# Pair interactions on one core: a third of the folds as accumulating DMAs, one unit in eight by ScalarE and GpSimd, and two groups to a visit of sums

**Trace summary.** One profiled execution on the slowest core, in us unless ns is written; L12 is line 12 of the kernel. 1 busy time (PEld: TensorE's weight loads), 2 busy tenths in 40 slices (PEclk: granted clock), 3 DMA queues, 4 the chain that ended last, 5 costly groups with the idle time before them and its releaser, 6 DMA issues.

```text
span 642.1 us, 7354 instructions
## 1 busy us (share of the span) xinstructions
PE 629.1 (98%) x3152; PEld 209.3 (33%) x3152; DVE 571.0 (89%) x496; ACT 16.1 (3%) x25; POOL 499.6 (78%) x114
## 2 busy tenths in 40 slices
PE   4999999999999999999999999999999999999997
PEld 2233333333333333333333333333333333333332
DVE  2998899989986889989997789998999687999890
ACT  0000000000000000000000000000000000000001
POOL 0978599879993769978996558995999475899670
PEclk9999999999999999999999999999999999999999
DMA  8992600162105240044302342006320505000000
GB/s 339 425 400 101 230 0 1 58 237 99 66 2 213 54 192 1 0 179 149 132 2 72 141 166 80 1 1 230 131 98 1 187 27 181 1 0 2 1 0 34
DMA packets 13424, 67.94 MB, mean 106 GB/s; under 512 B 1616, under 2 KB 1744, under 8 KB 11344
## 3 DMA queue, kind: packets, MB, share of 16 engines
q1 hardware_dynamic: 10368, 56.63, 23.8%
q10 hardware_dynamic: 3024, 10.84, 4.2%
HBM read 65.37 MB, written 2.10 MB: 105 GB/s over the span
## 4 chain that ended last, share of the span: by engine, by line
PE 98%; DMA 1%; ACT 0%; ACTq 0%; issue 0%
PE terms L240 72%; PE sums L251 21%; PE y_ps L272 4%; DMA bias_sb<-in_bias 1%; PE terms L272 0%; ACT y_sb L357 0%; ACT products L357 0%; ACT pair_sums L353 0%; ACTq L362 0%; ACTq L349 0%; ACTq L359 0%; ACTq L356 0%
## 5 line engine op out<-in xcount | busy, mean ns | idle before, releaser
L342 POOL TENSOR_TENSOR folds<-products 128x2048 f32<-128x2048 f32 x110 | 499.4, 4543 | 122.9 <-DVE products L332 117.3
L332 DVE TENSOR_TENSOR products<-terms,quad_x 128x1024 f32<-128x1024 f32 x448 | 515.7, 1217 | 50.5 <-PE terms L240 49.5
L240 PE MATMUL terms<-x_sb,k_sb 64*128 64x512 f32 x1984 | 472.8, 610 | 8.7 <-DMA bias_sb<-in_bias 8.5
L240 PEld LDWEIGHTS terms<-x_sb,k_sb 64*128 64x128 f32 x1984 | 173.8, 187 | 307.1 <-issue 164.0
L251 PE MATMUL sums<-folds,sel_sb 128*32 128x512 f32 x880 | 117.0, 604 | 0.0
L332 DVE TENSOR_TENSOR products<-terms,inner_x 128x1024 f32<-128x1024 f32 x48 | 55.4, 1217 | 5.8 <-PE terms L240 5.8
L251 PEld LDWEIGHTS sums<-folds,sel_sb 128*32 128x32 f32 x880 | 17.4, 107 | 83.2 <-issue 83.2
L272 PE MATMUL y_ps<-pair_sums,wt_sb 128*128 128x512 f32 x56 | 27.8, 618 | 0.7 <-ACT pair_sums L353 0.7
L251 PE MATMUL sums<-products,sel_sb 128*32 128x512 f32 x224 | 26.4, 593 | 0.0
L353 ACT COPY pair_sums<-sums 128x512 f32<-128x512 f32 x16 | 9.4, 585 | 475.9 <-PE sums L251 475.9
L272 PEld LDWEIGHTS y_ps<-pair_sums,wt_sb 128*128 128x128 f32 x56 | 9.5, 189 | 19.2 <-issue 17.6
## 6 DMA issues: line engine op xcount, KB each, us to landing
inner_x<-in_x_in SPq DMA_DIRECT2D x12, 2048.0 KB, 8.2
x_sb<-in_x SPq DMA_DIRECT2D x32, 512.0 KB, 7.7
quad_x<-in_x_quads SPq DMA_DIRECT2D x28, 512.0 KB, 3.3
k_sb<-in_k ACTq DMA_DIRECT2D x1, 1792.0 KB, 36.3
out_y<-y_sb ACTq DMA_DIRECT2D x7, 256.0 KB, 7.6
k_sb<-in_k ACTq DMA_DIRECT2D x1, 1536.0 KB, 29.2
k_sb<-in_k ACTq DMA_DIRECT2D x1, 1280.0 KB, 24.7
k_sb<-in_k ACTq DMA_DIRECT2D x4, 256.0 KB, 16.7
```

The costliest lines, as they stand in the source:

```text
L240: mm = pe.matmul(terms[n % TERM_RING][:, h, :], k_sb[64 * h:64 * h + 64, at:at + 128], x_sb[64 * h:64 * h + 64, x_slot(t, v), pr, :], star ...
L332: nc.vector.tensor_tensor(products[:, (G * t + g) % PRODUCT_RING, i], terms[n % TERM_RING][:, :, :], xi, ALU.mult).then_inc(products_ready, 1)
L342: nc.gpsimd.tensor_tensor(folds[:, f % FOLD_RING], z[:, :, 0, :], z[:, :, 1, :], ALU.add).then_inc(folds_ready, 1)
```

**Timings so far.**

| what | value |
|---|---|
| time, median of 3 runs (range) | 643.44 us (643.27 to 644.15) |
| time of the profiled execution | 644.43 us |
| its span | 642.1 us |
| PE (TensorE matmul) busy | 629.1 us (98%), 3152 instructions |
| DVE (VectorE) busy | 571.0 us (89%), 496 |
| POOL (GpSimd) busy | 499.6 us (78%), 114 |
| ACT (ScalarE) busy | 16.1 us (3%), 25 |
| DMA | 67.94 MB, mean 106 GB/s |
| granted TensorE clock | full in every slice |
| chain that ended last | PE 98%: terms L240 72%, sums L251 21%, y_ps L272 4% |

**Computes.**

```python
# x: (2048, 32, 64)   kernel: (64, 496, 64)   W: (256, 496)   b: (256,)
p = x[:, rows, :]
q = x[:, cols, :]
pij = einsum('bpe,dpe,bpd->bp', p, kernel, q)
y = pij @ W.T + b
```

**Modification.**

- 9 of the 28 quad groups of each tile are folded by an accumulating DMA that GpSimd issues (SBUF to SBUF, 128x2048 fp32), no longer by GpSimd's own add. GpSimd's folds are now in place.
- 16 of the 124 units of each tile (10 in quad groups, 6 in the in groups) are taken out of PSUM by a ScalarE copy into `stage` and multiplied by GpSimd.
- `products` (ring of 3 groups) and `folds` (ring of 4) become `firsts` (even units, ring of 6 groups) and `seconds` (odd units, ring of 3).
- 31 visits of one group a tile become 18 visits: 13 of two groups and 5 of one. y of a tile is computed at four places, all in the next tile.
- The first terms wait for no constants (the wait stands after the first group's terms), the first loads are reordered over the SP and ACT queues, the ring of x has 4 slots in place of 5, and the first in group comes before the groups of quad 3.

```diff
-X_RING = 5
+X_RING = 4
 TERM_RING = 3
-PRODUCT_RING = 3
-FOLD_RING = 4
+FIRST_RING = 6
+SECOND_RING = 3
+STAGE_RING = 2
...
-PHASES = [("quad", 1), ("quad", 2), ("quad", 3), ("in", 0), ("quad", 4), ("in", 1), ("quad", 5), ("quad", 6),
+PHASES = [("quad", 1), ("quad", 2), ("in", 0), ("quad", 3), ("quad", 4), ("in", 1), ("quad", 5), ("quad", 6),
           ("in", 2), ("quad", 7)]
...
-VISITS = sorted((g + (3 if GROUPS[g][0] == "quad" else 1), [g]) for g in range(G))
-
-Y_AT = {5: [(0, 0), (0, 1)], 6: [(0, 2), (0, 3)], 8: [(1, 0), (1, 1)], 11: [(1, 2), (1, 3)]}
+DMA_GROUPS = (2, 6, 9, 13, 16, 19, 22, 26, 29)
+POOL_UNITS = [(g, 0) for g in (0, 4, 7, 10, 14, 17, 20, 24, 27, 30)] + [(g, i) for g in IN_GROUP for i in (0, 2)]
+
+VISITS = [(4, [0, 1]), (6, [3, 2]), (8, [4, 5]), (10, [6, 7]), (11, [8]), (13, [9, 11]), (14, [10]), (17, [12, 13]),
+          (18, [14, 15]), (20, [16, 17]), (23, [18, 19]), (24, [20, 21]), (25, [23]), (26, [22]), (28, [24, 25]),
+          (30, [26, 27]), (31, [28]), (33, [29, 30])]
+
+Y_AT = {34: [(0, 0), (0, 1)], 36: [(0, 2), (0, 3)], 38: [(1, 0), (1, 1)], 40: [(1, 2), (1, 3)]}
...
+        def home(t, g, i):
+
+            at = G * t + g
+            return (firsts[:, at % FIRST_RING], seconds[:, at % SECOND_RING])[i % 2][:, i // 2, :]
+
+        def wait_home(eng, t, g, i):
+
+            before = G * t + g - (FIRST_RING, SECOND_RING)[i % 2]
+            if before >= 0:
+                if i % 2 and how_folded(*divmod(before, G)):
+                    wait_folded(eng, *divmod(before, G))
+                else:
+                    eng.wait_ge(groups_summed, summed(*divmod(before, G)))
...
         @block.sync
...
+            load_k(0)
+            load_x(0, 1, None)
+            load_k(1)
+            load_x(0, 2, None)
+            load_k(2)
+            load_x(0, 0, None)
+            load_in(0, 0, None)
+            load_x(0, 3, None)
...
         @block.tensor
...
-                if n >= TERM_RING:
-                    pe.wait_ge(products_ready, n - TERM_RING + 1)
+                wait_slot(t, g, i)
...
-            pe.wait_ge(consts_landed, 32)
             for t in range(TILES):
                 for g in range(G):
                     wait_inputs(t, g)
                     for i in range(GROUP):
                         unit_terms(t, g, i)
+                    if (t, g) == (0, 0):
+                        pe.wait_ge(consts_landed, 32)
...
         @block.gpsimd
         def _(pool):
-            for f, (t, g) in enumerate(FOLD_ORDER):
-                if f >= FOLD_RING:
-                    pool.wait_ge(groups_summed, summed(*FOLD_ORDER[f - FOLD_RING]))
-                pool.wait_ge(products_ready, N * t + GROUP * (g + 1))
-                z = products[:, (G * t + g) % PRODUCT_RING].rearrange("p (r c) h b -> p r c (h b)", c=2)
-                nc.gpsimd.tensor_tensor(folds[:, f % FOLD_RING], z[:, :, 0, :], z[:, :, 1, :], ALU.add).then_inc(folds_ready, 1)
+            for t in range(TILES):
+                for g in range(G):
+                    for i in range(GROUP):
+                        if by_pool(g, i):
+                            done = units_by(True, t, g, i)
+                            wait_factor(pool, t, g)
+                            wait_home(pool, t, g, i)
+                            pool.wait_ge(staged, done)
+                            nc.gpsimd.tensor_tensor(home(t, g, i).rearrange("p (h b) -> p h b", h=2),
+                                                    stage[:, (done - 1) % STAGE_RING].rearrange("p (h b) -> p h b", h=2),
+                                                    factor(g, i), ALU.mult).then_inc(pool_products_ready, 1)
...
+                    if how_folded(t, g) == "pool":
+                        wait_products(pool, t, g)
+                        nc.gpsimd.tensor_tensor(first, first, second, ALU.add).then_inc(folds_ready, 1)
+                    elif how_folded(t, g) == "dma":
+                        wait_products(pool, t, g)
+                        pool.dma_start(first, second, accum_op=ALU.add
+                                       ).then_inc(dma_folds_landed[FOLDS["dma"].index((t, g)) % 2], 16)
 
         @block.scalar
         def _(act):
...
+            def take_out(t, g, i):
...
+                act.wait_ge(terms_ready, n + 1)
+                nc.scalar.copy(stage[:, (done - 1) % STAGE_RING], terms[n % TERM_RING].rearrange("p h b -> p (h b)")
+                               ).then_inc(staged, 1)
```

More of the change, by code:

```diff
@@ L50, with how_folded, by_pool, units_by @@
 IN_UNITS = list(zip(EVEN_CHUNKS, ODD_CHUNKS))
-VISITS = sorted((g + (3 if GROUPS[g][0] == "quad" else 1), [g]) for g in range(G))
-Y_AT = {5: [(0, 0), (0, 1)], 6: [(0, 2), (0, 3)], 8: [(1, 0), (1, 1)], 11: [(1, 2), (1, 3)]}
+DMA_GROUPS = (2, 6, 9, 13, 16, 19, 22, 26, 29)
[4 more added lines that the diff above has]
+Y_AT = {34: [(0, 0), (0, 1)], 36: [(0, 2), (0, 3)], 38: [(1, 0), (1, 1)], 40: [(1, 2), (1, 3)]}
+SAVES = {10: 0, 18: 1, 26: 2, 33: 3}
+Y_SAVES = {36: 0, 40: 1}
 SUM_ORDER = [g for _, groups in VISITS for g in groups]
 LAST_UNFOLDED = (29, 30)
[L60 to L65, removed]
+def how_folded(t, g):
+    if GROUPS[g][0] == "in" or t == TILES - 1 and g in LAST_UNFOLDED:
+        return None
+    return "dma" if g in DMA_GROUPS else "pool"
+def by_pool(g, i):
+    return (g, i) in POOL_UNITS
+FOLDS = {how: [(t, g) for t in range(TILES) for g in range(G) if how_folded(t, g) == how] for how in ("pool", "dma")}
 def summed(t, g):
     return G * t + SUM_ORDER.index(g) + 1
+def units_by(pool, t, g, i):
+    per = sum(by_pool(h, j) == pool for h in range(G) for j in range(GROUP))
+    return per * t + sum(by_pool(h, j) == pool for h in range(G) for j in range(GROUP) if (h, j) <= (g, i))
 def pair_index(i, j):
@@ L135, in bass_pair_interactions @@
         inner_x = sb("inner_x", [128, GROUP, 2, COLS])
-        products = sb("products", [128, PRODUCT_RING, GROUP, 2, COLS])
-        folds = sb("folds", [128, FOLD_RING, 2, 2 * COLS])
+        firsts = sb("firsts", [128, FIRST_RING, 2, 2 * COLS])
+        seconds = sb("seconds", [128, SECOND_RING, 2, 2 * COLS])
+        stage = sb("stage", [128, STAGE_RING, 2 * COLS])
         pair_sums = sb("pair_sums", [128, BANKS, COLS])
@@ L154, in bass_pair_interactions @@
         terms_ready = sem("terms_ready")
+        staged = sem("staged")
         products_ready = sem("products_ready")
+        pool_products_ready = sem("pool_products_ready")
         folds_ready = sem("folds_ready")
+        dma_folds_landed = [sem(f"dma_folds_landed{i}") for i in range(2)]
         groups_summed = sem("groups_summed")
@@ L168, in wait_x, with wait_products, wait_folded, factor @@
             eng.wait_ge(x_landed[x_slot(t, v)], 16 * ((QUADS * t + v) // X_RING + 1))
+        def wait_products(eng, t, g):
+            eng.wait_ge(products_ready, units_by(False, t, g, GROUP))
+            if units_by(True, t, g, GROUP):
+                eng.wait_ge(pool_products_ready, units_by(True, t, g, GROUP))
+        def wait_folded(eng, t, g):
+            if how_folded(t, g) == "pool":
+                eng.wait_ge(folds_ready, FOLDS["pool"].index((t, g)) + 1)
+            else:
+                f = FOLDS["dma"].index((t, g))
+                eng.wait_ge(dma_folds_landed[f % 2], 16 * (f // 2 + 1))
+        def home(t, g, i):
[6 more added lines that the diff above has]
+                    wait_folded(eng, *divmod(before, G))
+                else:
+                    eng.wait_ge(groups_summed, summed(*divmod(before, G)))
+        def factor(g, i):
+            kind, a, u = GROUPS[g]
+            return inner_x[:, i] if kind == "in" else quad_x[:, u, i % 2, :].unsqueeze(1).to_broadcast([128, 2, COLS])
+        def wait_factor(eng, t, g):
+            kind, a, u = GROUPS[g]
+            if kind == "in":
+                eng.wait_ge(in_landed, 16 * (3 * t + a + 1))
+            else:
+                eng.wait_ge(quad_landed[u], 16 * (t + 1))
         block = ctx.enter_context(nc.Block())
@@ L173, in _, with load_k, load_x @@
         def _(sp):
-            def load_x(t, v, free):
+            def load_k(phase):
+                a = GROUP * 128 * sum(PHASE_GROUPS[:phase])
+                b = a + GROUP * 128 * PHASE_GROUPS[phase]
+                sp.dma_start(k_sb[:, a:b], k[:, a:b]).then_inc(k_landed[phase], 16)
+            def load_x(t, v, after):
                 if t == TILES:
                     return
-                if free:
-                    sp.wait_ge(terms_ready, free)
+                if after is not None:
+                    sp.wait_ge(terms_ready, N * after[0] + GROUP * (after[1] + 1))
@@ L179, in load_x, with load_quad, load_in @@
                 sp.dma_start(x_sb[:, x_slot(t, v)], x[t, v]).then_inc(x_landed[x_slot(t, v)], 16)
-            def load_quad(t, u, free):
+            def load_quad(t, u, after):
                 if t == TILES:
                     return
-                if free:
-                    sp.wait_ge(products_ready, free)
```

(118 more changed lines are left out.)

8 lines of the change are left out of this document (5 added, 3 removed).

**After the run.** The kernel now needs 3.8% more time.

| | before | after |
|---|---|---|
| time, median | 643.36 us (643.27 to 644.15, 4 runs) | 667.82 us (666.8 to 669.07, 4 runs) |
| ratio to before | | 1.0378, 95% interval 1.0359 to 1.0398 |
| profiled execution, its span | 644.43 us, 642.1 us | 669.07 us, 667.3 us |
| DVE / POOL / ACT busy | 571.0 / 499.6 / 16.1 us | 499.9 / 522.2 / 80.9 us |
| mean granted TensorE clock | 1.0 | 0.992 |

What follows compares the result with a forecast made beforehand. TensorE was taken as the bound, VectorE close behind: 631 us plus 11 us of VectorE's pace in the 642.1 us span. Savings of 17 (visits), some 3 (start) and about 5 us (pace), in all 25, gave 618 us, range 608 to 634.

Steps and rivals of the forecast that it cites:

- a visit costs 0.33 us of switching, 52 visits fewer save 17 us: On TensorE: each visit costs about 0.33 us of switching beside its work; going from 124 to 72 visits saves 17 us.
- Of the 11 us of VectorE's pace about 5 come back: 11 us of the span put down to VectorE's pace; with VectorE at 497 us, about 5 return, the rest goes to lumps.
- some 530 us and not the bound: GpSimd's 74 folds of 4.54 us, 64 products of 2.3 us and 36 DMA issues: some 530 us, busy but not bounding.
- The accumulating DMA takes 7 to 10 us and just fits the ring: Folds by DMA, 1 MB each: 7 to 10 us, against about 10 us left by the ring of seconds plus 2 from PSUM.
- The first matmul some 3 us earlier: At the kernel's start: the first matmul, held to 8.54 us by a constant, may start some 3 us earlier.
- The tail: The kernel's end: start and tail together counted at about 17 us of the span, with no saving or cost for the tail.
- The strongest way named for a slower end: Accumulating DMAs land after 15 us or more; VectorE waits about 4 us in 36 places, 144 us: about 700 us; slower 0.14.

**Why the prediction was wrong.**

The forecast was 618 us, faster by 25; the kernel took 667.8 us, slower by 24.5 (ratio 1.0378). The main cause is the visits of two groups. With one group a visit again, the kernel took 651.5 us, 16.3 us less (some 2 us of that because the first in group is then also summed one group sooner, about 0.5 us a tile); and the kernel before with nothing but two-group visits took 666.9 us, 22.9 us more than before. The 7.5 us that the kernel with visits of one group is still above the one before lie in the first tile.

**The step that failed: "a visit costs 0.33 us of switching, 52 visits fewer save 17 us".** The prediction said that the two engines hold each other up, but this term added up TensorE's instructions as if TensorE alone set the end, and gave the longer visits no price. The price of a switch was read rightly, but it is not what a visit costs. Before, a group took about the same time on both engines: TensorE makes four units in 3.64 us and a visit in 0.99, together 4.63, and VectorE makes four units at 1.13 us, 4.52. A one-group visit of 0.99 us is covered by the two units that VectorE still has in the 3 PSUM slots; the timeline showed no gap on VectorE in 14 units and three visits. A two-group visit takes 1.85 us and is not covered: 0.82 to 0.85 us idle each time. After the visit TensorE refills the slots in a few units and then waits for VectorE at 1.13 us a unit, so it cannot bring back what was lost. Two groups took 9.97 us with a double visit against 9.26 with two single ones. The page of the kernel after hides this, with PE busy 97%: matmul ends are modelled, and only the spacing of the weight loads (1.13 us between two visits, released by VectorE) shows that TensorE is held.

There was a smaller slip in the same term: visits of neighbours without terms between them already ran together before, three times a tile, so there were 28 visits a tile and not 31, and the visits saved were 40 and not 52: 13 us by the same price, not 17.

The Trainium skill, in "TensorEngine Tiling (Array Packing)", Key Properties, says that a change of tiling mode drains TensorE. The trace agrees that a change costs time (1.06 instead of 0.86 us for the unit before a visit), and the runs show that fewer changes can still be slower.

**"Of the 11 us of VectorE's pace about 5 come back": the work left VectorE, the time did not.** VectorE's busy time fell from 571.0 to 499.9 us, but it waits for TensorE instead. Busy time per engine in one tile, first before, then after, then with single visits (from start to end, us, busy with instructions, granted clock, DMA share, GB/s):

```profile
158.42:314.29 155.87, 155.85 (x788) 51.93 (x785) 142.77 (x125) 3.72 (x6) 127.13 (x29) 1.00 0.26 95
```

```profile
171.24:330.82 159.58, 158.77 (x788) 52.11 (x784) 124.95 (x108) 19.91 (x22) 131.78 (x45) 1.00 0.55 152
```

```profile
166.75:322.22 155.47, 155.33 (x788) 52.29 (x784) 125.27 (x109) 19.91 (x22) 131.82 (x45) 1.00 0.56 156
```

The columns after the length are PE, PEld, DVE, ACT and POOL. With single visits VectorE had 17.5 us less to do in the tile than before, and the tile was 0.4 us shorter: TensorE's own 3.64 + 0.99 us a group was already the 4.63 us that a group took. With double visits the 64 units taken off VectorE were worth 8.8 us (all units back on VectorE: 676.6 us), 0.14 us each. In a stretch with one such unit, from visit to visit 9.72 us instead of 9.97, TensorE makes one unit 0.86 instead of 1.13 us after the last and so reaches the visit about 0.27 us earlier. The rest of what VectorE was relieved of turned into waiting.

GpSimd was forecast at some 530 us and not the bound, and was busy 522.2 us; its folds are 75 and not 74 and the accumulating DMAs 35 and not 36, which changes nothing.

**"The accumulating DMA takes 7 to 10 us and just fits the ring": right in the steady state, wrong in the first tile.** The accumulating DMAs of the kernel after, first those issued up to 60 us, then those between 171 and 660 us (KB each, median us to landing):

```profile
firsts<-seconds POOLq DMA_DIRECT2D x2, 1024.0 KB, 12.5
```

```profile
firsts<-seconds POOLq DMA_DIRECT2D x26, 1024.0 KB, 7.8
```

In the later tiles of the kernel after, the profile shows no wait of VectorE for one. In the first tile the DMA engines are full of the first load (339 to 427 GB/s up to 50.6 us), the folds of groups 2 and 6 land after 13.3 and 11.8 us, and x of quad 4, asked for later because its ring has one slot less, makes TensorE wait 4.0 us. The late request alone is not the cause: with the ring at 5 slots and the early request that wait was gone and the kernel still took 667.4 us; the fold of group 6 then landed after 13.3 us and VectorE waited 3.4 us for it. The two folds alone were not moved in a run. With single visits, the ring at 5 and the two early folds back on GpSimd it took 645.9 us, 5.6 less than with single visits alone.

The Trainium skill, in "DMA: Bandwidth & Descriptors", Issuing engines are not separate DMA queues, says that transfers issued by any engine share the same 16 DMA engines; the 12.5 against 7.8 us of a DMA that GpSimd issues, beside a load that SP issues, agrees. The same page of the Trainium skill, in Anatomy of one DMA, fits a DMA issued by GpSimd with 2.0 us plus its bytes at 436 GB/s; by that the estimate for 1 MB is 4.4 us, and the accumulating one here took 7.8. No run here issued a plain one, so how much of the difference is the accumulating is not shown.

**"The first matmul some 3 us earlier": the sign was right, the size was 1.5 us.** On the kernel before, with nothing else of the change, the new start (the late wait for constants, the new order of the first loads, the first in group before quad 3) was worth 4.2 us (639.7 us): 1.5 in the first tile, and 0.8 in each later one. Since the start itself does not touch the later tiles, I put their share down to the in group's new place.

**The tail**, taken as unchanged, grew by 2.3 us from the start of the last group's terms to the end (22.9 against 20.6). One wait in it is new: ScalarE's operation on the last half of y now waits 2.07 us for the store of the first half, where before it waited 0.42 us for TensorE (kernel after, timeline):

```profile
664.13 0.69 ACT L460 ACTIVATE stage<-terms,bias_sb 128x512 f32<-128x512 f32 x1 [2.07 <-DMA out_y<-y_sb]
```

It explains the smaller part at most. With visits of one group the same wait was there (2.08 us) and the stretch took 21.5 us; in the kernel before with two-group visits the wait was the old 0.42 us and the stretch took 22.3. So the two-group visits account for 1.4 to 1.7 of the 2.3 us, and some 0.9 at most are left for the wait, which was not undone in a run of its own.

The strongest way named for a slower end, accumulating DMAs of 15 us or more with VectorE waiting for them in 36 places and about 700 us, is not what happened: they took 7.8 us in the later tiles, and waits for them show in the first tile alone. The slower end came through the visits, which the forecast had booked as a gain.

**What to carry to other kernels.**

When two engines alternate over a short ring, price a stretch from one visit to the next by walking through it, not by each engine's total: a burst on one engine is free only up to the work that the ring holds for the other (here two units of 1.13 us, less the 1.28 us until the first new unit is ready, so about 1 us), and an engine that is then throttled by the other cannot earn the loss back. Batching that saves switches can lose more than it saves, and relieving one of two balanced engines can be worth little: 17.5 us less for VectorE in a tile made it 0.4 us shorter. Before transfers are put into a path that used to have none, look at the stretch where the DMA engines are full, which is the first tile and not the average.

**What the runs showed that I had not expected.**

The stalls of the first tile cost clock as well. In the kernel before the granted clock is full throughout. In the kernel after, TensorE idles from 35 to 38.5 us and from 46.6 to 50.6 us, and after each of them comes a stretch at half clock (1.2 instead of 2.4 GHz). Windows of the kernel after (columns as above, the granted clock third from the end):

```profile
34.90:38.50 3.60, 0.18 (x2) 0.00 (x0) 1.24 (x2) 0.00 (x0) 1.76 (x1) 1.00 1.02 387
39.10:42.40 3.30, 3.30 (x10) 1.21 (x8) 2.78 (x3) 0.00 (x0) 1.58 (x1) 0.50 0.97 407
46.60:50.60 4.00, 0.05 (x4) 0.01 (x1) 2.75 (x3) 0.00 (x0) 0.88 (x1) 0.84 1.05 427
50.60:56.00 5.40, 5.38 (x14) 2.48 (x16) 1.23 (x1) 1.01 (x1) 2.02 (x1) 0.50 1.00 370
56.20:60.80 4.60, 4.60 (x20) 1.43 (x18) 4.58 (x5) 0.00 (x0) 2.27 (x2) 1.00 0.77 162
```

In the 5.4 us from 50.6 on TensorE ran 14 matmul records, in the 4.6 us from 56.2 on 20. In the half-clock stretch the passes of a unit started 0.86 us apart, where they otherwise start 0.43 us apart. So a 4 us wait for a load was followed by a stretch in which TensorE lost some 2.7 us more, half of 5.4 (an estimate from these spacings; how much of it reached the end is not shown).

GpSimd's fold of 4.54 us did not get longer with accumulating DMAs of 1 MB landing beside it (4,537 ns on average), and VectorE's multiply stayed at 1,216 ns while ScalarE took other units out of PSUM.
